# Two mixtures of experts: first gates, ups and gating moved ahead of the routing weights, fill products in between, four bias pieces moved

### What is the reference?

```python
# second mixture: 64 experts of 96, top 8 of them for each token
scores = softmax(x @ gate_w.T); topk_w, topk_ids = top_k(scores, 8)
topk_w = topk_w / (topk_w.sum(-1, keepdims=True) + 1e-20)
h = silu(x @ w_gate[e].T) * (x @ w_up[e].T)       # for each expert e chosen
y = sum over chosen e of topk_w * (h @ w_down[e].T)
# third mixture: a shared expert (256 hidden) without weight, and 8 of 128, top 2
combine = softmax(x @ router_w) kept at its two largest
y = silu(x @ shared_gate) * (x @ shared_up) @ shared_down
  + sum over e of combine[e] * ((silu(x @ gate_w[e]) * (x @ up_w[e])) @ down_w[e])
# fourth attention: scores = q k + bias, bias = rel_bias[bucket(s - t)]
```

### What does the change do?

In the second mixture TensorE does, after the first gates and ups, 17 fill products into bank 7 and the transposes of the routing weights, then the gates and ups of chunk 1, then the spread of chunk 0. ScalarE copies the rows ahead of the silu of chunk 1. VectorE gates chunk 1 (into TG) ahead of the weighing of chunk 0. In the third mixture the gates of chunk 1 go ahead of the turn of the weights, with 3 fill products ahead of them and 2 behind. Four of the twelve bias pieces go from the loop of the first `att_pool` to just ahead of the second. The first stage has two more fill products.

```diff
@@ mlstm_pe
+                if b == NB - 1:
+                    fill_pe(pe, 2, 2)
                 values_pe(pe, 2 * b + 1)
@@ moe_pe_up
-            a = MOE[m]["at"] + c
-            if hf == 0:
-                pe.wait_ge(sem("e_up_ready"), 2 * a + 2)
-            pe.wait_ge(sem("e_act"), 2 * a + hf - 1)
-            products(pe, bank(hf), three(UH[:, u, 0:128], UL[:, u, 0:128], XHh[hf], XLh[hf])).then_inc(sem("e_gate"), 1)
+            if not (isinstance(c, int) and c == 1):
+                moe2_pe_gate(pe, m, c, u, hf)
...
+        def moe2_pe_gate(pe, m, c, u, hf):
+
+            a = MOE[m]["at"] + c
+            if hf == 0:
+                pe.wait_ge(sem("e_up_ready"), 2 * a + 2)
+            pe.wait_ge(sem("e_act"), 2 * a + hf - 1)
+            products(pe, bank(hf), three(UH[:, u, 0:128], UL[:, u, 0:128], XHh[hf], XLh[hf])).then_inc(sem("e_gate"), 1)
@@ moe1_act
+                if isinstance(c, int) and c == 0:
+                    moe1_rows_act(act)
                 if not (isinstance(c, int) and c == CH2 - 1):
                     moe1_act_silu(act, c + 1, 1 - u)
-                if isinstance(c, int) and c == 0:
-                    moe1_rows_act(act)
@@ moe1_dve_gate
-            beyond(dve, "e_low", 2 * c)
-            dst = HF.rearrange("p i n -> p (i n)") if isinstance(c, int) and c < 2 else bank(4, 2)
+            first = isinstance(c, int) and c < 2
+            if not first:
+                beyond(dve, "e_low", 2 * c)
+            dst = (HF, TG)[c].rearrange("p i n -> p (i n)") if first else bank(4, 2)
@@ moe1_dve_weigh
-                    dve.tensor_tensor(bank(4 + hf), HF[:, hf, :], bank(4 + hf), ALU.mult)\
+                    dve.tensor_tensor(bank(4 + hf), (HF, TG)[c][:, hf, :], bank(4 + hf), ALU.mult)\
@@ moe1_pe, step
-                moe1_pe_up(pe, c, u)
+                if not (static and c == 1):
+                    moe1_pe_up(pe, c, u)
+                if static and c == 0:
+                    fill_pe(pe, 7, 17)
+                    moe1_rows_pe(pe)
                 if not (static and c == CH2 - 1):
                     moe1_pe_gate(pe, c + 1, 1 - u, h + u)
                 if static and c == 0:
-                    moe1_rows_pe(pe)
+                    moe1_pe_up(pe, 1, 1)
@@ moe_pe, step (third mixture)
                 if isinstance(c, int) and c == 0:
+                    fill_pe(pe, 7, 3)
+                    for hf in range(2):
+                        moe2_pe_gate(pe, m, 1, 1, hf)
+                    fill_pe(pe, 7, 2)
                     route_turn_pe(pe, 2)
@@ moe_dve, step
-                    moe1_dve_gate(dve, c, u)
+                    if not (isinstance(c, int) and c == 1):
+                        moe1_dve_gate(dve, c, u)
+                    if isinstance(c, int) and c == 0:
+                        moe1_dve_gate(dve, 1, 1)
@@ att_pool
-                if a == 0 and 1 <= b < 7:
+                if a == 0 and 1 <= b < 5:
@@ gpsimd block
             pool.wait_ge(sem("ld_late"), 16 * len(LATE))
+            for q in range(8, 12):
+                t5_pool(pool, q)
             att_pool(pool, 1)
```

### What does the profiler show before the change?

The page is one execution under the profiler, slowest core; times in us unless marked ns, Lnnn a source line. Parts: engine busy times, 40 slices in busy tenths (PEclk is TensorE's granted clock), DMA queues, the critical chain, the costliest instruction groups (busy, mean ns, idle before and its releaser), DMA issues.

```text
span 624.6 us, 16496 instructions
## 1 busy us (share of the span) xinstructions
PE 567.9 (91%) x5471; PEld 290.9 (47%) x5471; DVE 513.1 (82%) x1132; ACT 346.9 (56%) x699; POOL 247.2 (40%) x453
## 2 busy tenths in 40 slices
PE   4889899989879899968999999999999979997996
PEld 2444588736644355533444433433343435563443
DVE  6798877888889778775999999999999876677896
ACT  4878776576557334434656555655565763442554
POOL 3475010312772378851443444344433100325452
PEclk9999999999999999998999999999999999999999
DMA  8600100150000000004566565667566000001110
GB/s 319 220 2 2 65 9 2 26 133 2 4 2 1 3 3 2 3 13 116 142 172 171 168 182 171 166 172 180 171 170 175 6 1 2 3 2 40 30 50 34
DMA packets 34913, 48.91 MB, mean 78 GB/s; under 512 B 6756, under 2 KB 26800, under 8 KB 34472
## 3 DMA queue, kind: packets, MB, share of 16 engines
q1 hardware_dynamic: 34424, 47.40, 26.9%
q10 hardware_dynamic: 432, 0.73, 0.3%
HBM read 47.29 MB, written 0.82 MB: 77 GB/s over the span
## 4 chain that ended last, share of the span: by engine, by line
PE 44%; DVE 40%; ACT 7%; issue 4%; POOL 2%; DMA 1%; DVEq 0%; ACTq 0%; SPq 0%; POOLq 0%
PE PS L228 30%; DVE PS L1127 9%; DVE SHARED L1281 5%; DVE PS L1140 3%; ACT SHARED L1105 3%; DVE SHARED L1839 3%; PE PS L2081 2%; DVE MB L1975 2%; ACT SHARED L1076 2%; PE PS L2090 2%; DVE PS L1975 2%; PE PS L1953 2%; DVE REC L2098 1%; DVE STAT L395 1%; DVE SHARED L653 1%
## 5 line engine op out<-in xcount | busy, mean ns | idle before, releaser
L228 PE MATMUL PS<-XH,UH 128*128 128x512 f16 x232 | 89.6, 386 | 9.4 <-ACT SHARED L1076 4.6
L1105 ACT ACTIVATE SHARED<-PS 128x512 f16<-128x512 f32 x96 | 57.1, 597 | 71.9 <-DVE PS L1140 68.4
L228 PE MATMUL PS<-XL,UH 128*128 128x512 f16 x232 | 89.1, 384 | 0.0
L228 PE MATMUL PS<-XH,UL 128*128 128x512 f16 x232 | 88.9, 383 | 0.0
L2062 ACT ACTIVATE SHARED<-PS 128x512 f32<-128x512 f32 x96 | 52.1, 595 | 62.5 <-PE PS L228 48.8
L228 PE MATMUL PS<-SHARED,DNH 128*128 128x512 f16 x232 | 69.0, 379 | 2.1 <-DVE SHARED L1281 1.2
L1281 DVE TENSOR_TENSOR SHARED<-PS,SHARED 128x512 f16<-128x512 f32 x96 | 62.0, 686 | 6.8 <-ACT SHARED L1105 3.3
L1076 ACT ACTIVATE SHARED<-PS 128x512 f32<-128x512 f32 x96 | 57.2, 597 | 18.6 <-PE PS L228 16.2
L1034 POOL CAST DNH<-DF 128x128 f16<-128x128 f32 x58 | 19.3, 333 | 121.6 <-DMA DF<-in_down 93.3
L1140 DVE TENSOR_TENSOR PS<-PS,SHARED 128x512 f32<-128x512 f32 x92 | 59.7, 695 | 3.7
L1127 DVE TENSOR_TENSOR PS<-SHARED,PS 128x1024 f32<-128x1024 f32 x46 | 56.6, 1230 | 6.7 <-PE PS L228 0.7
(11 more groups left out here) (353 smaller groups left out, 1290.4 us busy)
## 6 DMA issues: line engine op xcount, KB each, us to landing
SHARED<-w_rows_dram SPq DMA_DIRECT2D x31, 384.0 KB, 3.6
SHARED<-w_rows_dram SPq DMA_DIRECT2D x30, 256.0 KB, 3.8
UF<-in_up SPq DMA_DIRECT2D x58, 128.0 KB, 3.4
SHARED<-w_rows_dram SPq DMA_DIRECT2D x31, 128.0 KB, 2.7
DF<-in_down SPq DMA_DIRECT2D x58, 64.0 KB, 3.0
V<-in_up SPq DMA_DIRECT2D x2, 1024.0 KB, 9.2
SHARED<-in_down SPq DMA_DIRECT2D x4, 512.0 KB
SHARED<-t_values_dram SPq DMA_DIRECT2D x2, 1024.0 KB, 10.5
```

The costliest lines, as they stand in the source:

```text
L228: last = pe.matmul(dst, l, r, start=start and i == 0, stop=stop and i == len(pairs) - 1)
L1105: act.activation(HHI[:, u, hf, :], bank(4 + hf) if m == 1 else HF[:, hf, :], ACT.Copy).then_inc(sem("e_high"), 1)
```

### How fast was the old version?

| what | value |
|---|---|
| time, median of 3 | 626.54 us |
| profiled execution, time | 626.4 us |
| profiled execution, span | 624.6 us |
| PE busy | 567.9 us (91%) |
| DVE busy | 513.1 us (82%) |
| ACT busy | 346.9 us (56%) |
| POOL busy | 247.2 us (40%) |
| chain that ended last | PE 44%, DVE 40%, ACT 7% |

### What was expected?

TensorE and VectorE were taken as both nearly full in the second mixture's steady chunks (PE 10.00, DVE 9.14 of 10 us). Gains of 2.4 + 1.3 + 0.2 - 0.2, about 3.7 us, gave 622.8 us, range 621.0 to 625.2.

### Faster or slower?

About level: a run takes 0.29% less time than it did.

| | median, us | runs | lowest to highest |
|---|---|---|---|
| before | 626.87 | 22 | 625.66 to 630.96 |
| changed | 625.14 | 22 | 622.74 to 627.74 |

The ratio is 0.9971, with a 95% interval of 0.9958 to 0.9984: 1.7 us less (by the ratio 1.8), where 3.7 us were forecast. The profiled execution of the changed kernel is one of its fastest, 623.11 us. Its span is 621.3 us against 624.6 us, so it shows 3.3 us of gain, and the median shows half of that. Both differences have to be explained: 3.3 against 3.7, and 1.7 against 3.3. Ratios are taken from fast runs alone, which leaves out one run of the kernel before (3020.75 us, among those beside the first four experiments).

A forecast was written before the change was run, and what follows sets the result against it.

The forecast's parts named there:

- second mixture: At its start, first weighing 1.3 us earlier and second gating out of the second weighing's way, 1.1 us: 2.4 us gain.
- third mixture: At its start, gate 1 in TensorE's 3.02 us wait: 1.8 us gain on TensorE, 0.8 on VectorE, counted as 1.3.
- four bias pieces: About 1.2 us each, moved from a full POOL loop to a gap of 14.76 us: perhaps 0.2 us gain.
- two fills in the first stage: Two more fill products in the first stage cost at most 0.4 us; the sum takes 0.2 us off.
- The fills: Second mixture's start: 17 products, about 3.7 us, fill TensorE's idle time; gate 1 and up 1 then run at full clock.
- The way to the other side: Clock falls during fills, the 17 take 7.3 us, rows come later, both new fills delay their stages: 629 us; slower: 0.05.

The follow-up runs named there:

- the first four experiments: Changed kernel with bias pieces back (623.34 us), with pieces behind the normalising operations (622.00), without mixture fills (626.62); kernel before with second mixture's change alone (624.32).

### Why was the forecast half right?

**The main cause of what was measured.** The gain, 1.7 us for 3.7 forecast, comes from the start of the second mixture, 2.9 us in the profile; that part alone took the kernel to 0.9956 of the time before (624.32 us against 626.84). It is halved by the four bias pieces, four elementwise operations of GpSimd that the change starts in a new place, where they hold VectorE up. With them back in their old place the kernel took 623.34 us, and with them in the new gap but started behind four normalising operations of VectorE 622.00 us, against 625.14 for the change as it stands (the kernel before: 626.84 to 626.87).

In the profiles, term by term:

| term | forecast, us | found, us |
|---|---|---|
| second mixture | +2.4 | +2.9 |
| third mixture | +1.3 | +1.7 |
| four bias pieces | +0.2 | -1.2 |
| two fills in the first stage | -0.2 | nothing seen |
| lag from the span's first 10 us on | not in it | -0.2 |
| sum | +3.7 | +3.2 |

That the profile's 3.3 us came near the forecast is luck: the two mixtures brought 0.9 us more than forecast, and the pieces 1.4 us less.

**Second mixture: expected 2.4 us, found 2.9.** The forecast was that the transposes of the routing weights follow directly on the weights, that the first weighing comes 1.3 us earlier, and that 1.1 us more is saved because the second gating no longer stands between the first low parts and the second weighing. The order came out so. From the start of the last weights operation to the first weighing it is now 5.65 us (282.46 to 288.11) instead of 7.24 (281.17 to 288.41), 1.6 us less, and the second weighing gains 1.3 us more. That the lead would last was right too: 1.6 us ahead at the first steady chunk (294.97 us for 296.55) and 1.6 us ahead 270 us later.

**The fills were rightly taken as what keeps the clock in the second mixture.** Without the fills of both mixtures, but with all the new orders, the kernel took 626.62 us, no different from before (ratio 0.9997). In its profile the mean granted clock was 0.78 in the 4 us around the end of 4.47 us of idle TensorE, where it is 1.00 with the fills, and the second mixture gained 1.1 us instead of 2.9. The third mixture gained 1.6 us there even without its fills.

**Third mixture: expected 1.3 us, found 1.7.** The forecast took the middle between what TensorE (1.8) and VectorE (0.8) would gain. TensorE's number was the right one: the first down product comes 3.07 us behind the turn of the weights instead of 4.73, and TensorE's lead stayed.

**The step that failed: that the four bias pieces, moved to a gap of POOL (GpSimd), gain perhaps 0.2 us.** The pieces cost 1.2 us on balance. Their leaving the second attention gave 1.4 us: two small VectorE operations beside them fell from 0.97 and 1.11 us to 0.41 and 0.28. Their arrival cost 2.6 us: four normalising operations of VectorE, 1.11 us together, took 3.65. The forecast looked at POOL's idle time alone (14.76 us of it) and not at what VectorE does in it. That it is these operations and not the work of POOL was shown by one wait that starts the same four pieces behind them: they take 4.50 us as before, VectorE's operations beside them, which read PSUM, keep their time (1.41 us for two), and the kernel is 4.8 us below the kernel before.

The Trainium skill, page "SBUF — State Buffer", section "SBUF: two separate sides", says that VectorE and GpSimd share a pair of SBUF ports as an exclusive lock, that VectorE's side of it are operations in a two-port mode or with two SBUF inputs (the latter only against a GpSimd operation that reads SBUF), and that the one that comes second waits for the other's whole instruction. This case's traces agree: 0.28 us became 1.11 us beside pieces of about 1.1 us, while operations with a PSUM operand and the batch statistics, with one SBUF input, were left alone. In which mode the slowed operations ran, no row shows.

**The step that was missing: the clock is not the same in every execution.** The sum was made as if the full clock were kept everywhere. Three of the 22 executions of the changed kernel had a mean clock of 1.000 and took 622.74 to 623.11 us, 3.8 to 4.1 us below the median before; the other nineteen had 0.989 to 0.997 and took 623.71 to 627.74 us. The mean clock is not all of it, as the nine at 0.992 alone took 625.32 to 627.62 us. Executions of the kernel before spread too, from 0.994 (625.5 us) to 0.984 and 0.986 (up to 629.2 us). In the longest of nine further executions of the changed kernel the clock fell to half at 201 us of the span, near the end of VectorE's hold-up, until 211 us, and cost 3.1 us there. Fill products beside the hold-up brought the median from 625.77 to 624.90 us, which points the same way, though the intervals overlap. Falls at other places were seen as well: from 176 to 188 us in four of the five traces whose kernel no longer has the pieces there, and in none of the three with them. What causes these falls, and how much of the 1.6 us between the profile's gain (3.3) and the median's (1.7) they are, stays open.

**The way to the other side** that was named, that the clock falls during the 17 fills and they take 7.3 us, did not come: the 17 took 3.83 us in both profiles of the changed kernel.

### What carries over to other kernels?

Idle time of GpSimd is not free room: before moving elementwise work there, look at what VectorE does in that gap, and put the work beside VectorE operations that read PSUM, not beside tensor_scalar operations that run in SBUF alone. Work that fills TensorE's wait with useful products and idle fills pays twice, since the products behind it run at full clock, but the gain has to be measured with the fills left out before it is put down to the order. Where one kernel's executions differ by 4 us, in good part through the clock, compare profiles place by place and read each execution's mean clock before believing a difference of 2 us in the medians.

### What did the runs show of the hardware?

- A tensor_scalar of VectorE on 128x4 elements in SBUF took 0.28 us alone and 1.11 us beside a GpSimd piece (128x512, about 1.1 us); of four on 128x128 elements, 1.11 us together when alone, three took about 1.1 us each beside the pieces, as the transposes that wait for them start 1.0 to 1.1 us apart.
- VectorE's batch statistics, also in SBUF alone, took 0.29 us beside such a piece and 0.29 us without.
- The same kernel ran with mean granted clocks from 1.000 to 0.986, taking from 622.7 to 628.1 us. The Trainium skill, page "TensorE: Matmul & The Clock Gate", section "What's actually happening", says that the number of slow matmuls at a kernel's start differs from run to run of one kernel; in this case the differences lie in the middle of the kernel too (no fall there in the changed kernel's first profile, falls at 177 and at 201 us in its second).
- The clock fell once behind a stretch in which TensorE was not idle for long at a time: three transposes of 0.3 us with idle times of 0.7 to 0.8 us between them. In the first profile of the same kernel it did not fall at that place.
